# A state-space scan stage: operand offsets in SBUF changed, and two VectorE operations placed elsewhere in its order

**Profile.** One profiled execution on the slowest core, in us unless ns is written; L12 is line 12 of the kernel. 1 busy time (PEld: TensorE's weight loads), 2 busy tenths in 40 slices (PEclk: granted clock), 3 DMA queues, 4 the chain that ended last, 5 costly groups with the idle time before them and its releaser, 6 DMA issues.

```text
span 1538.3 us, 35060 instructions; the slowest of 8 cores (1531.9 to 1538.3 us)
## 1 busy us (share of the span) xinstructions
PE 1492.2 (97%) x13990; PEld 1176.0 (76%) x13990; DVE 1192.5 (78%) x1911; ACT 766.0 (50%) x1344; POOL 635.1 (41%) x411
## 2 busy tenths in 40 slices
PE   8999999999999998889899999999999998999999
PEld 8999999999999995344455555555555554899999
DVE  6777777776555556899999999999999999433444
ACT  0000000244343324787878787888878785354322
POOL 0000000000000000889888899889899888300000
PEclk9999999999999999999999999999999999999999
DMA  6845545245322311898879887898888887000001
GB/s 195 267 174 197 194 175 198 81 116 158 104 84 88 102 45 52 192 241 216 208 180 218 221 210 201 214 224 208 209 204 220 205 230 211 3 4 5 5 33 60
DMA packets 123347, 236.59 MB, mean 154 GB/s; under 512 B 26544, under 2 KB 109872, under 8 KB 123184
## 3 DMA queue, kind: packets, MB, share of 16 engines
q1 hardware_dynamic: 118288, 207.73, 50.5%
q10 hardware_dynamic: 4896, 26.62, 4.3%
HBM read 190.95 MB, written 43.35 MB: 152 GB/s over the span
## 4 chain that ended last, share of the span: by engine, by line
PE 49%; PEld 18%; DVE 15%; issue 12%; ACT 3%; DMA 1%; POOL 1%; DVEq 0%; PEldq 0%; SPq 0%; ACTq 0%; POOLq 0%
PE ps L282 18%; PEld ps L282 18%; PE ps L951 14%; DVE ps L699 7%; DVE da L727 5%; PE ps L799 3%; PE ps L747 3%; PE ps L476 2%; PE ps L676 2%; PE ps L677 2%; PE ps L498 1%; ACT da L689 1%; DVE parts L628 1%; DMA dsp<-delta_copy 1%; DVE da L725 1%
## 5 line engine op out<-in xcount | busy, mean ns | idle before, releaser
L282 PE MATMUL ps<-xparts,signs 128*128 128x392 f32 x3072 | 568.4, 347 | 5.5 <-DVE xparts L306 3.3
L282 PEld LDWEIGHTS ps<-xparts,signs 128*128 128x128 f32 x3072 | 566.5, 189 | 7.5 <-DVE xparts L306 4.0
L736 POOL TENSOR_TENSOR room<-da,bsp 128x896 f32<-128x896 f32 x224 | 442.1, 1977 | 67.7 <-DVE da L725 48.4
L727 DVE TENSOR_TENSOR_SCAN da<-da,ps 128x449 f32<-128x449 f32 (+1 forms) x336 | 355.5, 1072 | 3.2 <-ACT da L689 3.2
L1404 POOL MEMSET seld<- 128x2048 f32 x1 | 1.8, 1812 | 586.5 <-DVEq L193 586.5
L326 DVE BATCH_NORM_STATS2 stats<-ps 128x6 f32<-128x392 f32 x256 | 144.8, 567 | 103.2 <-PE ps L282 103.2
L689 ACT ACTIVATE da<-da,nega 128x448 f32<-128x448 f32 x336 | 211.9, 661 | 13.4 <-DMA da<-delta_copy 12.7
L699 DVE TENSOR_TENSOR ps<-ps,bsp 128x448 f32<-128x448 f32 x336 | 204.3, 608 | 11.8 <-PE ps L677 11.8
L676 PE MATMUL ps<-parts,seld 128*128 128x448 f32 x336 | 183.7, 547 | 18.5 <-DVE da L727 16.9
L971 DVE SCALAR_TENSOR_TENSOR pv<-ps,R 128x56 f32<-128x56 f32 (+1 forms) x394 | 95.3, 242 | 131.2 <-PE ps L951 127.9
L951 PE MATMUL ps<-pv,early 128*64 128x56 f32 x6600 | 193.3, 220 | 0.6 <-ACT pv L1001 0.6
(11 more groups left out here) (142 smaller groups left out, 1579.2 us busy)
## 6 DMA issues: line engine op xcount, KB each, us to landing
da<-delta_copy SPq DMA_DIRECT2D x336, 224.0 KB, 5.9
xpad<-in_x_pairs SPq DMA_DIRECT2D x31, 841.0 KB, 4.5
da<-delta_u_copy SPq DMA_DIRECT2D x112, 224.0 KB, 5.7
dsp<-delta_copy SPq DMA_DIRECT2D x112, 224.0 KB, 5.7
y_pairs<-yout ACTq DMA_DIRECT2D x30, 784.0 KB, 4.3
yin<-y_pairs SPq DMA_DIRECT2D x30, 784.0 KB, 4.4
delta_copy<-dlt SPq DMA_DIRECT2D x28, 224.0 KB, 2.4
delta_u_copy<-dlt SPq DMA_DIRECT2D x28, 224.0 KB, 7.2
```

What stands on the lines that cost most here:

```text
L282: mm = pe.matmul(ps[:, b * QT + q, 0:QN], signs[:, layer, kx * 2 + ab, :], xparts[:, b, part, q * QR + ab:q * QR + ab + QR, kx:kx + W], st ...
L727: v.tensor_tensor_scan(a, a, d, start, ALU.mult, ALU.add).then_inc(S["scan_done"], 1)
L736: g.tensor_tensor(prod[:, j % 8:j % 8 + 2, :], elements(j, 2, n), bsp[:, n % 2, 1:2, :].to_broadcast([P, 2, T]), ALU.mult).then_inc(S["pro ...
```

**Old kernel.**

| | us |
|---|---|
| profiled execution, its own time | 1540.31 |
| span of the profiled (slowest) core | 1538.3 |
| all cores, spans | 1531.9 to 1538.3 |
| VectorE (DVE) busy in the span | 1192.5 (78%) |
| GpSimd (POOL) busy in the span | 635.1 (41%) |
| TensorE (PE) busy in the span | 1492.2 (97%) |
| GpSimd's `times_c` L736, 224 of them, busy | 442.1 |
| VectorE's idle time ahead of `drive` L699, 900 to 1200 us, put down to PE L677 | 2.0 |
| VectorE's idle time ahead of the gate L755, 900 to 1200 us, put down to PE L747 | 1.4 |

**Task.**

```python
xn = (xf - mu) / jnp.sqrt(var + EPS) * ln_g + ln_b
u = jax.nn.silu(xc.transpose(0, 2, 1) + conv_b)
delta = jax.nn.softplus(jnp.einsum('glr,dr->gld', dt, dt_proj_w) + dt_proj_b)
def step(h, inputs):
    d_t, u_t, B_t, C_t = inputs
    dA = jnp.exp(d_t[..., None] * A)
    h = h * dA + (d_t * u_t)[..., None] * B_t[:, None, :]
    y = jnp.einsum('gdn,gn->gd', h, C_t)
    return (h, y)
```

**Modification.** The rows of `da` become longer, and image i now starts 2 + 4(N-1-i) elements into its row in place of N-1-i. `xrstd`, `u` and `drelu`, the second operands of three GpSimd operations, start 2 elements into longer rows. On VectorE `low_part` moves from behind scan 5 to ahead of scan 7 (in tile 0 from behind scan 10 to ahead of scan 11), and `ln_sum` from behind scan 15 to ahead of scan 11; both then stand behind the `drive` of the following unit.

```diff
--- before.py
+++ after.py
@@ -41,14 +41,15 @@
          11: ["conv3", "conv4", "over", "sum1"], 12: ["bc1"], 13: ["lnv"], 15: ["conv5", "sum2"]}
 ACT_AT = {5: ["high", "silu", "u", "z", "exp", "evacuate"], 6: ["relu"], 8: ["dt"], 9: ["bc0"],
           10: ["line0", "dt2"], 11: ["lnc"], 12: ["shift"], 14: ["bc1", "lnv"], 15: ["line1", "convolved"]}
-DVE_AT = {2: ["gate"], 5: ["low"], 6: ["row0"], 9: ["row1"], 14: ["log"],
-          15: ["ln_sum"]}
+DVE_AT = {2: ["gate"], 6: ["row0"], 9: ["row1"], 14: ["log"]}
+DVE_AHEAD = {7: ["low"], 11: ["ln_sum"]}
 POOL_AT = {0: ["delta_u"], 3: ["times_rstd"], 14: ["delta"]}
 SP_AT = {1: ["copy"], 8: ["copy_u"], 5: ["ln_load"], 14: ["weights"]}
 
 
 ACT_FIRST = {0: ["shift_first"], 1: ["dt_first"], 2: ["log_first"], 9: ["high"]}
-DVE_FIRST = {5: ["log_first"], 10: ["low"]}
+DVE_FIRST = {5: ["log_first"]}
+DVE_FIRST_AHEAD = {11: ["low"]}
 POOL_FIRST = {4: ["delta_first"], 5: ["delta_u"]}
 PE_FIRST = {4: ["over_first"]}
 SP_FIRST = {5: ["ln_load"], 9: ["copy", "copy_u"]}
@@ -65,6 +66,9 @@
 LEAD = {"du": 3, "decay": 2, "drive": 1, "load": 6, "pool_load": 9, "pool_drive": 3}
 
 POOLED = (3, 7, 11, 15)
+
+
+SKEW, STRIDE = 2, 4
 
 TASKS = [{"tap0": "u"}.get(n, n) for j in range(16) for n in PE_AT.get(j, ())
          if n[:2] in ("bc", "ln", "z", "dt") or n in ("tap0", "over")]
@@ -162,12 +166,12 @@
             xcen = sb(m, "xcen", [P, 2, T])
             xsq = sb(m, "xsq", [P, 2, T])
             xvar = sb(m, "xvar", [P, T])
-            xrstd = sb(m, "xrstd", [P, 2, T])
+            xrstd = sb(m, "xrstd", [P, 2, 2 * SKEW + T])[:, :, SKEW:SKEW + T]
             xn = sb(m, "xn", [P, PAIRS, 3 + 2 * T])
-            u = sb(m, "u", [P, 4, T])
+            u = sb(m, "u", [P, 4, 2 * SKEW + T])[:, :, SKEW:SKEW + T]
             sz = sb(m, "sz", [P, 4, T])
             dabs = sb(m, "dabs", [P, T])
-            drelu = sb(m, "drelu", [P, T])
+            drelu = sb(m, "drelu", [P, 2 * SKEW + T])[:, SKEW:SKEW + T]
             dexp = sb(m, "dexp", [P, T])
             dln = sb(m, "dln", [P, T])
             dw = sb(m, "dw", [P, T])
@@ -176,7 +180,7 @@
             parts = sb(m, "parts", [P, 2, 2, T], F32R)
             seld = sb(m, "seld", [P, UN, P], F32R)
             bsp = sb(m, "bsp", [P, 2, 2, T])
-            da = sb(m, "da", [P, UN, T + N])
+            da = sb(m, "da", [P, UN, T + SKEW + STRIDE * (N - 1) + 2])
             dsp = sb(m, "dsp", [P, 2, T])
             yg = sb(m, "yg", [P, T])
             xpad3 = sb(m, "xpad3", [P, N, H + 2, HALF + 1])
@@ -444,10 +448,14 @@
         def span(buf, a, n, back):
             return buf[:, a + n - 1:a - 1 if a else None:-1] if back else buf[:, a:a + n]
 
+        def left(i):
+
+            return SKEW + STRIDE * (N - 1 - i)
+
         def elements(j, n, tile):
 
             i, kt = place(tile)
-            lo = N - 1 - i + (kt + 1) % 2
+            lo = left(i) + (kt + 1) % 2
             return da[:, j:j + n, lo:lo + T]
 
         def drives(bank, lo=1, hi=T + 1):
@@ -712,7 +720,7 @@
             else:
                 v.wait_ge(S["dbu_done"], driven(n, j))
             i, kt = place(n)
-            bank, lo = j % 4, N - 1 - i
+            bank, lo = j % 4, left(i)
             h = da[:, j, lo:lo + T + 1]
             if kt == 0:
                 start, a, d = 0.0, h[:, 1:], drives(bank)
@@ -1365,19 +1373,19 @@
                     n, i = later(tile, j + LEAD["drive"])
                     if n < TILES:
                         drive(v, n, i)
+                    for name in at(DVE_AHEAD, DVE_FIRST_AHEAD, ("low",), tile, j):
+                        if name == "low":
+                            if tile + 1 < TILES:
+                                low_part(v, tile + 1)
+                        elif tile in STARTED:
+                            ln_sum(v, STARTED[tile])
                     scan(v, tile, j)
-                    for name in at(DVE_AT, DVE_FIRST, ("low",), tile, j):
+                    for name in at(DVE_AT, DVE_FIRST, (), tile, j):
                         if name == "log_first":
                             log_sum(v, 1)
                         elif name == "gate":
                             if tile:
                                 gate(v, tile - 1)
-                        elif name == "low":
-                            if tile + 1 < TILES:
-                                low_part(v, tile + 1)
-                        elif name == "ln_sum":
-                            if tile in STARTED:
-                                ln_sum(v, STARTED[tile])
                         elif name.startswith("row"):
                             m = step_in(tile, int(name[3:]))
                             if m:
```

**Forecast.** VectorE was taken to bound the scan stage; 4 us from less waiting plus 7 us from the moves made 11 us, from 1540.7 to about 1530 us, range 1521 to 1537.5 us.

**After the run.** New time over old: 1.0035, so close to no change.

The changed kernel took 1545.4 us (median of 9 runs, from 1544.09 us), against 1540.71 us before; the ratio is 1.0035 with a 95% interval of 1.0023 to 1.0046, so it is slower, by about 5 us. Some runs (one of these 9, at 1569.24 us) show a lower granted clock on one die and take longer; ratios and causes here are taken from the others alone. The span of the profiled execution's slowest core was 1544.2 us (1538.3 before), the cores lay between 1539.8 and 1544.2 us.

What follows compares the result with a forecast made beforehand.

Steps and rivals of the forecast that it cites:

- VectorE sets the pace in the scan stage, so only its time counts: Scan stage: VectorE busy 296.55 of 300 us, GpSimd 274.99; gains only from VectorE's work and its 3.45 us idle.
- With the new offsets GpSimd's product with C takes 1.77 us in every tile: GpSimd's products with C in the scan stage: 1.77 us throughout instead of a 2.01 us mean, about 2 us a tile.
- GpSimd's speed spares VectorE some 4 us of waiting: VectorE's idle time in the scan stage: at most some 8 us over 28 tiles to gain, 4 counted.
- Placed where GpSimd waits for the next scan, the low part and norm's sum fall to 0.60 and 0.66 us, together 7 us less: VectorE's moved operations: 5.6 us from 28 low parts, 3.2 us from 14 norm sums; 7 of 8.8 us counted.
- The rival, that norm's sum ahead of scan 11 makes GpSimd and then TensorE late: Late in 14 tiles, low part still colliding: 4 us lost, 1545 us; chance of slower by over 0.2%: 0.04.
- The product of 2.49 us: GpSimd product in the earlier trace, said to run beside the low part's 0.89 us and be itself stretched.

**Why the prediction was wrong.**

The main cause of the outcome: the low part of du (delta times u, less its high part), a VectorE subtraction with both inputs in SBUF, is held up while a GpSimd product runs, and in its new place it starts inside one in every tile; in the kernel before a GpSimd operation held it up in about half of the tiles. Its 27 executions in the scan stage took 30.4 us instead of 21.3 us (medians of the cores), and the stage, in which VectorE sets the pace, became 7.6 us longer (702.2 for 694.6 us). Both halves of the change have a part in it. With the new offsets alone the low part already took 26.6 us in its old place and the stage 698.8 us; the moves did the rest. With one thing else changed, GpSimd's norm product behind unit 1 instead of unit 3, so that GpSimd is 0.6 us further when the low part comes, the low parts took 23.3 us, the stage 695.0 us and the kernel 1537.93 us for 1545.4 us.

- *VectorE sets the pace in the scan stage, so only its time counts.* Right: it was busy 296.6 of 300 us before and 296.7 after. GpSimd's 67.4 us less work (635.1 to 567.7 us) didn't shorten the kernel: with the new offsets alone the time was 1541.8 us, ratio 1.0005, and the core in the middle of the eight was 2.3 us slower than before.
- *With the new offsets GpSimd's product with C takes 1.77 us in every tile.* Right: 1.762 to 1.786 us after, for all 224, where it was 1.762 to 2.498 us.
- *GpSimd's speed spares VectorE some 4 us of waiting.* Mis-sized: the time VectorE stood idle ahead of the product with B was 11.8 us before and 11.2 us after over the whole span, and its idle time in 300 us of the stage was 3.45 us before and 3.27 us after. A side effect went the other way: a quicker GpSimd changes what the low part meets. In its old place behind scan 5, with the new offsets alone, it took 26.6 us for 21.3 us, while norm's sum fell from 9.7 to 7.2 us.
- *Placed where GpSimd waits for the next scan, the low part and norm's sum fall to 0.60 and 0.66 us, together 7 us less.* This step failed: together they rose from 31.0 to 39.6 us, by 8.6 us. GpSimd does wait for scan 7, for 1.62 us, but before that it does the product for units 4 and 5, which scan 5 releases. VectorE comes to the low part after scan 6, a row step and one product with B, 1.46 us after that 1.77 us product began (0.87 us where GpSimd has done the norm's product first). So the low part waited 0.3 or 0.9 us for the product's end and then took 0.48 us: 0.79 or 1.38 us, in turn from tile to tile over most of the stage. Norm's sum, ahead of scan 11, met the product for units 8 and 9 in the same way: 0.79 us in the later tiles where 0.66 us was forecast, its sum 9.2 us for 9.7 us. It is also done only 11 times in the scan loop, not 14, so that even at 0.66 us it could have saved 2.5 us and not 3.2. A wait named in the groups says what ended an idle stretch, not when it began; the start and end of the product ahead of it had to be read from the timeline beside VectorE's order.
- *The rival, that norm's sum ahead of scan 11 makes GpSimd and then TensorE late.* It gave the right time, 1545 us, by the wrong mechanism: it did have the low part still colliding, but at no added cost, and took its 4 us from GpSimd's lateness. With both operations left ahead of scans 7 and 11 and the norm product alone moved, the kernel was faster than before (0.9984, interval 0.9973 to 0.9995).

The trace of the kernel before already held the pattern. Its low part of 0.89 us at 1032.05 us started inside the GpSimd product below, which ended at 1032.46 us, and ended 0.48 us after it:

```profile
1031.31 1.15 POOL L705 TENSOR_TENSOR da<-da,bsp 128x448 f32<-128x448 f32 x1
```

The product of 2.49 us that the prediction took for the one that held it up started later and was itself stretched.

With the low part alone moved back behind scan 5, the low parts took 3.8 us less than in the changed kernel, but the stage was only 1.9 us and the core in the middle 1.6 us shorter (1540.1 for 1541.7 us); the slowest core's time, 1544.7 for 1545.4 us, doesn't resolve this. In that kernel's trace VectorE's scans take up 1.7 us more, nearly all in units 6 and 14 of a tile, and its idle time 0.5 us more (means of the cores). Why the two scans take longer stays open.

**What to carry to other kernels.**

Where two engines exclude one another, a VectorE operation with both inputs in SBUF is to be put not where the other engine will wait at some point, but where the timeline shows it idle at the moment the operation starts. To find such a place, start both engines' orders at the last event that releases them both, and add up the durations from there. A speed-up of the engine that doesn't set the pace moves that phase, so such places have to be read again after it. Here the best of the measured kernels (1533.0 us, ratio 0.9955) kept the old places and cleared the GpSimd operation that stood in the way.

**What the runs showed of the hardware.**

The exclusion is for whole operations. In the changed kernel's 27 tiles the low part ended 0.48 to 0.49 us after the GpSimd product that it had started in, on all 8 cores, wherever in the product it started (0.57 to 1.47 us in). With the low part back behind scan 5, a GpSimd product that starts while the low part runs is stretched instead, from 1.77 to 2.15 us. VectorE's products and scans with one operand in PSUM stayed at 0.59 to 0.65 and 1.05 to 1.11 us in every run, beside GpSimd or not. The Trainium skill, "SBUF — State Buffer", section "Summary: rules for kernel authors", says that when a VectorE instruction has two SBUF inputs while a GpSimd instruction reads SBUF, the one that issues second fully blocks until the first has finished. The waiting of the low part (0.48 us after the product's end) and the stretched GpSimd product (2.15 us) agree with it; the next lines go beyond it.

One low part of the kernel before (core 4) waited longer than for one operation. GpSimd and then VectorE:

```profile
752.46 1.13 POOL L560 TENSOR_TENSOR xcen<-xcen,xrstd 128x448 f32<-128x448 f32 x1
753.56 1.12 POOL L705 TENSOR_TENSOR da<-da,bsp 128x448 f32<-128x448 f32 x1
754.64 2.06 POOL L736 TENSOR_TENSOR room<-da,bsp 128x896 f32<-128x896 f32 x1
```

```profile
752.99 4.20 DVE L628 TENSOR_TENSOR parts<-dlt,parts 128x448 fp32r<-128x448 f32 x1
```

It started 0.53 us into the first of three GpSimd operations that followed each other without a gap and ended 0.49 us after the third: the low part did not get its turn at either boundary. In other tiles the next GpSimd operation was the one that waited; what decides it no run here shows.

GpSimd's products of the same shape have two speeds. Counted from the start of each operand's tensor, where both inputs start on a multiple of four elements, or one of them one element past it, they take 2.10 us for 896 elements and 1.15 us for 448; with one input two or three elements past, 1.77 and 0.98 us. Which of the kernel before's 28 tiles are which was worked out from the order of the images, and the trace agrees in every tile: 14 of them are quick. After the change, when one input of each starts two or three past, all of them showed the quicker speed. Why the start matters no run here shows.
